# Attention on one core: the products that spread the negated maximum made 128 rows deep (126 of them zero) instead of 2

## What was changed

The stationary operand of ones grows from 2 x 128 to 128 x 128, and the moving operand that holds the negated maximum from 2 to 128 partitions. GpSimd zeroes it once at the start; afterwards ScalarE writes only partitions 0 and 1 of it, as before, and waits once for the zeroing. Both products that use the pair (L791 and L799) contract over 128 rows, of which 126 are zero; their outputs stay the same.

```diff
-        ones_two = sb("ones_two", [2, P], F32R)
+        ones_all = sb("ones_all", [P, P], F32R)
-        max_rows = sb("max_rows", [2, 2, BANK], F32R)
+        max_rows = sb("max_rows", [P, 2, BANK], F32R)
...
-            pool.memset(ones_two[:, :].bitcast(F32), 1.0).then_inc(sem("ones_done"), 1)
+            pool.memset(ones_all[:, :].bitcast(F32), 1.0).then_inc(sem("ones_done"), 1)
...
+            pool.memset(max_rows[:, :, :].bitcast(F32), 0.0).then_inc(sem("max_rows_zero"), 1)
...
             def rows_of_max(b, j):
                 act.wait_ge(sem("max_rows_ready"), b * NC + j + 1)
-                act.activation(max_rows[:, j % 2, 0:width(j)], ps_1[0:2, 0:width(j)], ACT.Copy).then_inc(
+                act.wait_ge(sem("max_rows_zero"), 1)
+                act.activation(max_rows[0:2, j % 2, 0:width(j)], ps_1[0:2, 0:width(j)], ACT.Copy).then_inc(
                     sem("max_rows_done"), 1)
...
-                pe.matmul(ps_s[plan.order[tile] % BANKS][:, :], ones_two[:, :], max_rows[:, j % 2, :], start=False, stop=True,
+                pe.matmul(ps_s[plan.order[tile] % BANKS][:, :], ones_all[:, :], max_rows[:, j % 2, :], start=False, stop=True,
                           skip_group_check=True).then_inc(sem("less_max_done"), 1)
...
-                pe.matmul(ps_bc[:, 0:w], ones_two[:, :], max_rows[:, j % 2, 0:w], start=True, stop=True).then_inc(
+                pe.matmul(ps_bc[:, 0:w], ones_all[:, :], max_rows[:, j % 2, 0:w], start=True, stop=True).then_inc(
                     sem("bc_ready"), 1)
```

## The computation

```python
def layer0(x, Wp, bp, W1, b1, W2, b2):             # x: 16 x 48 x 48 x 96
    x = x + (pos @ Wp + bp)[None]
    xf = x.reshape(16, 2304, 96)
    scores = jnp.einsum('bnd,bmd->bnm', xf, xf)
    attn = jax.nn.softmax(scores, axis=-1)
    out = jnp.einsum('bnm,bmd->bnd', attn, xf)
    out = jax.nn.relu(out @ W1 + b1) @ W2 + b2
    out = out.reshape(16, 48, 48, 96) + x
    return (out - mean(out)) * rsqrt(var(out) + 1e-5)   # mean and var over each image
# layer 1: layer norm, four GRU directions over the 2304 tokens, a gate, a projection
```

## Baseline

| what | value |
|---|---|
| time, median of 3 runs | 8569.81 us (8558.06 to 8570.66) |
| the profiled execution's own time | 8543.23 us |
| its span | 8541.4 us |
| TensorE matmul busy | 7061.7 us, 83% |
| VectorE, ScalarE, GpSimd busy | 70%, 59%, 23% |

### Its profile

How to read it: one execution, slowest core, us unless ns; L and a number is a source line. 1 busy time by engine, 2 the same in 40 slices (tenths; PEclk the granted TensorE clock), 3 DMA queues, 4 the chain that set the end, 5 groups by cost and what they waited for, 6 DMA issues and landing times.

```text
span 8541.4 us, 284396 instructions
## 1 busy us (share of the span) xinstructions
PE 7061.7 (83%) x106306; PEld 5535.2 (65%) x106306; DVE 5992.0 (70%) x22162; ACT 5037.3 (59%) x17252; POOL 1924.5 (23%) x1708
## 2 busy tenths in 40 slices
PE   8888888888888885777777777777888898888988
PEld 5555555555555554666666666666777777777777
DVE  5666666666676764666666666666888888888887
ACT  6666666666666663555555555555555555565555
POOL 5655655655665660000000000000000000000000
PEclk9888888888888885555555555555555555555555
DMA  0111111111111111000000000000111111111111
GB/s 22 18 17 17 21 17 17 17 17 17 17 17 17 17 17 26 17 17 17 16 16 17 17 17 16 15 17 23 56 52 54 55 55 55 53 53 55 55 55 54
DMA packets 481061, 245.16 MB, mean 29 GB/s; under 512 B 317407, under 2 KB 451423, under 8 KB 479169
## 3 DMA queue, kind: packets, MB, share of 16 engines
q1 hardware_dynamic: 480804, 242.66, 12.5%
HBM read 143.48 MB, written 99.09 MB: 28 GB/s over the span
## 4 chain that ended last, share of the span: by engine, by line
PE 40%; ACT 10%; DVE 9%; issue 2%; DMA 0%; ACTq 0%; DVEq 0%
PE ps_rz L1260 10%; PE ps_rz L1264 7%; PE ps_rz L1262 6%; DVE new L1179 4%; DVE h_hi L1181 4%; ACT z L1116 4%; ACT cand L1121 3%; PE ps_g L1283 3%; PE ps_ns L1260 3%; PE ps_ns L1262 3%; PE ps_ns L1264 3%; PE ps_g L1302 2%; ACT zc L1118 2%; PE ps_rz L1248 1%; PE ps_rz L1250 1%
## 5 line engine op out<-in xcount | busy, mean ns | idle before, releaser
L1260 PE MATMUL ps_rz<-h_hi,wh_hi 97*128 97x16 f16 x18432 | 1586.3, 177 | 995.6 <-DVE h_hi L1181 937.9
L1260 PEld LDWEIGHTS ps_rz<-h_hi,wh_hi 97*128 97x128 f16 x18432 | 1215.8, 104 | 1571.1 <-DVE h_hi L1181 1555.7
L1262 PE MATMUL ps_rz<-h_hi,wh_lo 97*128 97x16 f16 x18432 | 1539.1, 174 | 0.0
L1103 ACT ACTIVATE hist<-state 96x64 f32<-96x64 f32 x2304 | 736.1, 319 | 1064.8 <-DVE state L1183 1064.8
L1262 PEld LDWEIGHTS ps_rz<-h_hi,wh_lo 97*128 97x128 f16 x18432 | 1242.5, 105 | 0.0
L1168 DVE TENSOR_TENSOR t<-ps_ns,r 96x64 f32<-96x64 f32 x2304 | 508.7, 221 | 1020.6 <-ACT r L1113 1020.6
L1264 PE MATMUL ps_rz<-h_lo,wh_hi 96*128 96x16 f16 x18432 | 1215.7, 176 | 0.0
L1260 PE MATMUL ps_ns<-h_hi,wh_hi 97*128 97x16 f16 x9216 | 1047.6, 174 | 0.0
L1262 PE MATMUL ps_ns<-h_hi,wh_lo 97*128 97x16 f16 x9216 | 1047.4, 174 | 0.0
L588 DVE TENSOR_REDUCE part_max<-ps_s 128x1 f32<-128x512 f32 x512 | 353.8, 691 | 846.5 <-PE ps_s L782 844.5
L414 POOL TENSOR_TENSOR p_lo<-kept_full,p_hi 128x512 fp32r<-128x512 f32 x640 | 825.2, 1301 | 469.6 <-ACT p_hi L487 293.1
(11 more groups left out here) (166 smaller groups left out, 19731.6 us busy)
## 6 DMA issues: line engine op xcount, KB each, us to landing
state_scratch<-hist SPq DMA_DIRECT2D x288, 192.0 KB, 2.1
xw<-xhat_scratch SPq DMA_DIRECT2D x288, 96.0 KB, 2.0
h_fw<-state_scratch SPq DMA_DIRECT2D x144, 192.0 KB, 2.9
h_rv<-state_scratch SPq DMA_DIRECT2D x144, 192.0 KB, 2.8
xT<-in_xT SPq DMA_DIRECT2D x16, 864.0 KB, 15.7
x_raw<-in_x SPq DMA_DIRECT2D x16, 864.0 KB, 5.5
x_scratch<-norm SPq DMA_DIRECT2D x16, 864.0 KB, 4.7
xhat_scratch<-xhT SPq DMA_DIRECT2D x16, 864.0 KB, 14.9
```

The lines of the kernel that those rows point to most:

```text
L1103: act.activation(hist[c][:, f, :, :, j], state[c][:, :].rearrange("d (k b) -> d k b", k=DK), ACT.Copy).then_inc(sem(f"hist_done{c}"), 1)
L1260: pe.matmul(out, wh_hi[:, w, :], h_hi[c][:, cols], start=(g == 2 and k == 0), stop=False, skip_group_check=True)
L1262: pe.matmul(out, wh_lo[:, w, :], h_hi[c][:, cols], start=False, stop=False, skip_group_check=True)
```

## Timing with the edit

Change in run time: -3.9%.

The changed kernel takes 8215.55 us (median of 4 runs, 8205.16 to 8236.43) against 8563.93 us before (4 runs, 8533.53 to 8570.66): a ratio of 0.9607, 95% interval 0.9589 to 0.9625, or 348 us less. The profiled execution's span is 8203.2 us. All of it lies in the attention stage: from the span's start to the first product of the recurrent stage pass 2920.8 us instead of 3259.3, and from there to the last product 5279.0 instead of 5278.7.

What follows compares the result with a forecast made beforehand. TensorE was taken to bound the kernel at the 2-row products: 512 brackets of 0.40 us, 205 us, some 10 more outside brackets, less a tenth to a fifth for waits, about 185. Predicted 8385 us from 8569.81, range 8320 to 8460.

Steps and rivals of the forecast that it cites:

- a little more: Attention stage: stretches at half clock make the 205 us from the brackets a little more; no size of its own.
- TensorE bounds where the spreading products stand: Around the 2-row products, TensorE has work for all of a 6 us stretch, VectorE for 3.1, ScalarE for 3.4.
- depth costs no time in the stream: In 512-column products, 128 rows should stream in the time of 2; 0.23 us start to start at 96 rows.
- the time is lost at the change of shape: On entering and on leaving the 2-row shape, TensorE loses 0.2 us each; products all at 96 to 128 rows avoid it.
- each bracket gives back 0.40 us: L827 over two 2-row products to L781: 1.32 us against 0.92 undisturbed, so 0.40 us back at each of 512 brackets.
- The forecast's own counter-argument: At the 2-row products the gap belongs to the maximum's wait and stays; with zeroing and colder clock 8580 us; slower 0.02.
- the tenth to a fifth: Share taken off the gain where TensorE waits for VectorE's maximum or GpSimd's low part anyway; leaves about 185 us.
- 205: Direct tiles, 32 in each of 16 images: 512 brackets of 0.40 us give 205 us.
- a colder clock: Part of the slower case: the deeper product only costs its zeroing and a colder clock, 8580 us; slower 0.02.
- the zeroing costs a microsecond or two: At the kernel's start, the zeroing costs a microsecond or two.

## Review

### Why the direction was right and the size half of what came

The prediction was 185 us less, within 110 to 250; 348 us came (8563.93 to 8215.55 us). The main cause of the outcome is the shape of the spreading products, those that spread the negated maximum: with everything else equal, 64 rows take 8512.59 us and 65 rows 8264.25, 248 us apart. With 2 or 64 rows among products of 96 and 128 such a product costs a passage on the way in and one on the way out, and it keeps the clock down besides. The step of the prediction that failed is the clock, which it put at "a little more": some 225 of the 339 us between the two traces came through it, while the shorter distances from one product's start to the next gave some 133, which alone lies inside the range. "Half clock" is below the time that TensorE's clock stood at 1.2 GHz instead of 2.4 between its first and last rise in the attention stage.

**That TensorE bounds where the spreading products stand, and that depth costs no time in the stream: right.** At full clock the distance from the start of a 512-column product to the next is 0.23 us at 96 and at 128 rows, where nothing is waited for. The trace has the weights of the 2-row product loaded in 0.18 us and those of the 128-row one in 0.19. The Trainium skill, page "TensorE: Matmul & The Clock Gate", Part 2, says that the time of a weight load scales with the columns and not with the rows; these loads agree.

**That the time is lost at the change of shape: right.** Around a lone spreading product the medians of the three distances (from the product ahead to it, from it to the next, and on to the one behind that) fell from 0.318, 0.421 and 0.316 us to 0.233, 0.335 and 0.233. With 64 rows they were the old ones, with 65 the new ones. And with a 2-row product of only two columns put behind each 128-row one the kernel took 8465.36 us, where the same product 128 rows deep gave 8303.93. The Trainium skill, page "TensorEngine Tiling (Array Packing)", section "Tiling Modes", lists arrays of 32, 64 and 128 rows and says under "Key Properties" that a switch of the mode drains the engine. The step between 64 and 65 rows agrees with both; that the 2-row product ran in such a mode no trace shows.

**That each bracket gives back 0.40 us: mis-sized.** A bracket is a spreading product, or two in a row, with the passage into its shape and the one out of it. The medians of the three distances shrank by 0.085, 0.086 and 0.083 us, 0.25 us in all; the four distances from which the 0.40 was read, over two spreading products in a row, shrank by 0.27, from 1.32 to 1.05. What I had charged to the shape held 0.1 us there that isn't the shape's: the second spreading product waits for its tile's maximum, its weights are loaded only behind that wait, and so its distance stays at 0.34 us where an undisturbed one is 0.23. The forecast's own counter-argument, that the gap belongs to the wait, was true of that tenth of a microsecond. Taken place by place at full clock, the waits decide: at the 233 lone spreading products with no idle time of TensorE ahead of them, the three distances together went from 0.97 to 0.64 us (0.35 less at the median), and at the 132 with idle time ahead in both kernels, from 1.24 to 1.10 (0.13 less). So 0.40 was nearly the gain of a place without a wait and three times that of one with it; the tenth to a fifth that the prediction took off for the waits was too little. I took the excess over an undisturbed distance for the change's gain; part of it was there for another reason. Compared start by start, the distances beside spreading products that ran at the same clock in both kernels gave 111 us, not 205. With the passages in those where the clock differed (259 distances of about 0.085 us, an estimate) it is some 133 us, and 20 us went back into more waiting at full clock elsewhere, 18 of them ahead of the transposes behind an image's normalization, which wait for VectorE.

**That half clock makes it "a little more": the larger miss.** I took the clock as given and only scaled the passages with it. But the clock moved: the mean granted clock of the attention stage rose from 0.86 to 0.94, the time at half clock fell from 877 to 287 us, the falls from 91 to 48. The prediction had a colder clock only among its reasons for a slower kernel. The distances whose clock differed between the two kernels gave 247 us, 174 of them on products that the change doesn't touch. Without the estimated 22 us of passages among them, about 225 us came through the clock, two thirds of the 339 us between the two traces. As a check, 590 us less at half clock can give back at most half of itself, 295 us.

**Why the clock moved: two causes, both shown.** The first is the shape: from 64 to 65 rows the time at half clock fell from 771 to 515 us, and 121 of the 245 us between those traces lie where the clock differed; two traces of one and the same kernel differ by 30 to 65 us in this time. The second is the depth itself: from 65 to 128 rows (8256.77 to 8223.3 us on one chip) and from 2 to 64 rows (8550.53 to 8512.59) the distances at the same clock came to 0.4 us less and 8 us more in all, yet the kernel gained 33 and 38 us, with 133 and 106 us less at half clock. The granted clock of every whole execution bears it out: 0.645 to 0.651 at 65 rows and 0.653 or 0.654 at 128, 0.634 to 0.638 at 2 and 0.641 to 0.643 at 64. The rows added to the moving operand hold zeros in all of these (those added to the weights hold ones), and so the clock rose although the added rows change no output. The Trainium skill, page "TensorE: Matmul & The Clock Gate", Part 1, says that the gate sets the clock by how busy TensorE has been. The step from 64 to 65 rows agrees, as the gaps shrank and the clock rose; at 65 and 128 rows the distances are the same and the clock still differs, so that here the depth of a product counted besides. That passages alone bring all of the half clock back, as I supposed next, is refuted: with the passages put back behind 128-row products the time at half clock was 539 us, not 800 or more.

**That the zeroing costs a microsecond or two: right.** It takes 0.95 us on GpSimd and ends 2.8 us after the start, while TensorE's first product starts at 8.8 us.

```profile
1.85 0.95 POOL L383 MEMSET max_rows<- 128x1024 f32 x1
```

What stays open: how much of the shape's share of the clock is due to the gaps and how much to a product on part of the array counting for less. No run separates the two.

### To carry to other kernels

A small contraction in the middle of full ones is not cheap on TensorE: padding it with zeros past 64 rows here took on the mean about 0.25 us off each of 592 places, and 65 rows were enough for that. Where a kernel's granted clock is neither at one level nor the other on the mean, price a change of TensorE's work in clock as well: count the time at half clock, and give a range that holds some of it coming back. And when a gap is read as the cost of a suspected cause, subtract what a wait would leave there anyway.

### What the hardware showed unexpectedly

Zero rows are not free of effect: at equal shapes and equal distances at full clock, 63 more rows, zeros in the moving operand and ones in the weights, in 592 of some 11000 products raised the mean granted clock of the stage from 0.91 to 0.93 and saved 32 us (about 9 either way); 62 more rows below the step saved 38 us. The step of the shape lies between 64 and 65 rows, and 64 rows cost the same distances as 2 (0.319, 0.424, 0.315 against 0.318, 0.421, 0.316 us). A two-column product costs 0.03 us to the next start in the shape of its neighbours and 0.20 us in another.
